# Another order of the same steps on TensorE, ScalarE, VectorE and GpSimd in a gated delta-rule layer

## The diff under test

Only the four lists of steps change; every step is kept and none is added. On TensorE and ScalarE the four `at` steps come ahead of most of `gcb`; the K turns, Q projections and `eg` steps change places. `qT.1` moves behind the Z projections; `qT.2` and `kq.0` move between `LM.0.1` and `MY.0.0`; `kq.1`, `kq.2`, `kq.3`, `st.0`, `st.1` and `total` change places later on. On VectorE `ss.Q.0` goes between the two flips, the K by Q products and `YX` are spread differently among V's taps, and `below.1` comes before `ye.3`. On GpSimd `pad` (memsets of X and Y1) comes second, `preset` (memsets of Y0 and X) goes from before the masks to between two packs, and `kroot.1` goes ahead.

```diff
--- before.py
+++ after.py
@@ -35,38 +35,38 @@
 
 ORDERS = {
     "tensor": """
-        ba proj.K.0 gc proj.K.1 proj.K.2 at.0 at.1 gcb.0 gcb.1 at.2 proj.K.3 at.3 gcb.2 proj.K.4 gcb.3 proj.K.5
-        proj.K.6 proj.K.7 kT.0 proj.Q.0 kU.0 gram.0.0 gram.0.1 kT.1 kU.1 proj.Q.1 gram.1.0 gram.1.1 kU.2 kT.2
-        gram.2.0 gram.2.1 kT.3 proj.Q.2 kU.3 gram.3.0 proj.Q.3 gram.3.1 proj.Q.4 eg.0 eg.1 eg.2 proj.Q.5
-        proj.Q.6 proj.Q.7 proj.V.0 proj.V.1 proj.V.2 proj.V.3 qT.0 proj.V.4 proj.V.5 proj.V.6 proj.V.7 qT.1
-        proj.Z.0 proj.Z.1 proj.Z.2 proj.Z.3 LM.0.0 LM.0.1 MY.0.0 MY.0.1 kq.0 vT.0.0 qT.2 vT.0.1 kq.1 LM.1.0
-        LM.1.1 LM.0.2 LM.0.3 MY.1.0 MY.1.1 MY.0.2 MY.0.3 kq.2 vT.1.0 LM.1.2 LM.1.3 vT.1.1 MY.1.2 vT.2.0 ye.0
-        vT.2.1 ye.1 MY.1.3 qT.3 kq.3 total st.0 st.1 kS.0 ye.2 eg.3 kS.1 vT.3.0 vT.3.1 yo.0 yo.1 o.0 o.1 ye.3
-        st.2 st.3 kS.2 kS.3 oT.0 oT.1 yo.2 yo.3 o.2 o.3 out.0 oT.2 out.1 oT.3 out.2 out.3""",
+        ba proj.K.0 gc proj.K.1 proj.K.2 at.0 at.1 at.2 at.3 proj.K.3 gcb.0 gcb.1 proj.K.4 proj.K.5 gcb.2 gcb.3
+        proj.K.6 proj.K.7 proj.Q.0 kT.0 kU.0 kU.1 gram.0.0 proj.Q.1 kT.1 proj.Q.2 gram.0.1 gram.1.0 gram.1.1
+        kT.2 kU.2 kU.3 gram.2.0 gram.2.1 kT.3 proj.Q.3 gram.3.0 gram.3.1 eg.0 eg.1 proj.Q.4 proj.Q.5 proj.Q.6
+        proj.Q.7 eg.2 proj.V.0 proj.V.1 proj.V.2 proj.V.3 proj.V.4 qT.0 proj.V.5 proj.V.6 proj.V.7 proj.Z.0
+        proj.Z.1 proj.Z.2 proj.Z.3 qT.1 LM.0.0 LM.0.1 qT.2 kq.0 MY.0.0 MY.0.1 LM.1.0 vT.0.0 vT.0.1 LM.0.2 LM.1.1
+        LM.0.3 kq.1 kq.2 MY.0.2 MY.1.0 MY.0.3 MY.1.1 LM.1.2 LM.1.3 vT.1.0 ye.0 vT.1.1 vT.2.0 MY.1.2 vT.2.1 ye.1
+        kq.3 st.0 MY.1.3 st.1 qT.3 total eg.3 kS.0 kS.1 ye.2 yo.0 vT.3.0 yo.1 vT.3.1 o.0 o.1 ye.3 st.2 st.3 kS.2
+        kS.3 oT.0 oT.1 yo.2 yo.3 o.2 o.3 out.0 oT.2 out.1 oT.3 out.2 out.3""",
     "scalar": """
-        xnT gates proj.K.0 proj.K.1 proj.K.2 at.0 at.1 gcb.0 at.2 proj.K.3 at.3 gcb.1 gcb.2 proj.K.4 gcb.3
-        silu_set silu.K.0 proj.K.5 proj.K.6 silu.K.1 silu.K.2 proj.K.7 silu.K.3 silu.K.4 proj.Q.0 kT.0 kC.0 kU.0
-        kU.1 proj.Q.1 kT.1 silu.K.5 kC.1 silu.K.6 silu.K.7 kT.2 kU.2 kC.2 kT.3 kU.3 kC.3 proj.Q.2 proj.Q.3
-        proj.Q.4 pack.3.0 xp exp_set eg.0 proj.Q.5 proj.Q.6 proj.Q.7 proj.V.0 proj.V.1 kroot.0 silu_set silu.Q.0
-        silu.Q.1 tap.2.0 proj.V.2 proj.V.3 silu.Q.2 tap.2.1 tap.2.2 tap.2.3 silu.Q.3 proj.V.4 proj.V.5 exp_set
-        eg.1 eg.2 egl kroot.1 qT.0 proj.V.6 proj.V.7 tap.2.4 tap.2.5 tap.2.6 silu_set z.0 tap.2.7 z.1 z.2 z.3
-        silu.Q.4 place.3 place.2 LM.0.0 LM.0.1 qT.1 silu.Q.5 silu.Q.6 MY.0.0 silu.V.0 silu.Q.7 silu.V.1 MY.0.1
-        wsum.0 vT.0.0 vT.0.1 qT.2 LM.1.0 LM.1.1 silu.V.2 LM.0.2 LM.0.3 wsum.1 silu.V.3 MY.0.2 MY.1.0 MY.0.3
-        MY.1.1 LM.1.2 silu.V.4 LM.1.3 silu.V.5 vT.1.0 vT.1.1 vT.2.0 MY.1.2 wsum.2 vT.2.1 MY.1.3 st.0 silu.V.6
-        qT.3 st.1 silu.V.7 exp_set eg.3 yo.0 yo.1 vT.3.0 vT.3.1 o.0 o.1 fac.0 st.2 fac.1 st.3 oT.0 oT.1 yo.2
-        yo.3 o.2 fac.2 o.3 fac.3 oT.2 oT.3""",
+        xnT gates proj.K.0 proj.K.1 proj.K.2 at.0 at.1 at.2 gcb.0 proj.K.3 at.3 gcb.1 proj.K.4 proj.K.5 gcb.2
+        gcb.3 silu_set silu.K.0 silu.K.1 proj.K.6 silu.K.2 silu.K.3 proj.K.7 proj.Q.0 kT.0 kU.0 kU.1 proj.Q.1
+        kC.0 silu.K.4 silu.K.5 silu.K.6 kT.1 kC.1 silu.K.7 kT.2 kU.2 kC.2 kU.3 kT.3 kC.3 xp proj.Q.2 pack.3.0
+        proj.Q.3 proj.Q.4 proj.Q.5 exp_set kroot.0 eg.0 silu_set silu.Q.0 proj.Q.6 proj.Q.7 proj.V.0 proj.V.1
+        tap.2.0 silu.Q.1 silu.Q.2 silu.Q.3 exp_set eg.1 proj.V.2 tap.2.1 tap.2.2 egl proj.V.3 proj.V.4 tap.2.3
+        tap.2.4 proj.V.5 proj.V.6 eg.2 kroot.1 silu_set qT.0 z.0 silu.Q.4 proj.V.7 tap.2.5 silu.Q.5 silu.Q.6
+        tap.2.6 z.1 z.2 z.3 tap.2.7 place.3 place.2 LM.0.0 LM.0.1 qT.1 silu.V.0 MY.0.0 MY.0.1 silu.V.1 qT.2
+        LM.1.0 vT.0.0 vT.0.1 silu.V.2 LM.0.2 LM.0.3 silu.V.3 wsum.0 LM.1.1 MY.0.2 wsum.1 MY.0.3 MY.1.0 MY.1.1
+        silu.V.4 silu.V.5 LM.1.2 LM.1.3 vT.1.0 silu.Q.7 vT.1.1 vT.2.0 vT.2.1 MY.1.2 wsum.2 st.0 st.1 MY.1.3 qT.3
+        silu.V.6 silu.V.7 exp_set eg.3 yo.0 vT.3.0 yo.1 vT.3.1 o.0 o.1 fac.0 st.2 fac.1 st.3 oT.0 oT.1 yo.2 yo.3
+        o.2 fac.2 o.3 fac.3 oT.2 oT.3""",
     "vector": """
         xnT gate_ins gates gc proj.K.0 proj.K.1 proj.K.2 proj.K.3 proj.K.4 proj.K.5 proj.K.6 proj.K.7 knorm.0
         gram.0.0 gram.0.1 knorm.1 gram.1.0 gram.1.1 knorm.2 gram.2.0 gram.2.1 knorm.3 gram.3.0 gram.3.1 pack.3.1
-        pack.3.3 blocks sub.0.62 flip.1 flip.0 proj.V.0 proj.V.1 proj.V.2 YX.0.0 kq.0 kq.1 YX.0.1 proj.V.3
-        proj.V.4 proj.V.5 kq.2 YX.0.2 YX.0.3 proj.V.6 proj.V.7 ye.0 ye.1 kq.3 total kS.0 kS.1 ss.Q.0 ye.2 ss.Q.1
-        below.0 digits.0 fac.0 ye.3 fac.1 ss.Q.2 o.0 o.1 kS.2 kS.3 below.1 digits.1 fac.2 o.2 ss.Q.3 fac.3 o.3
+        pack.3.3 blocks sub.0.62 flip.1 ss.Q.0 flip.0 proj.V.0 proj.V.1 ss.Q.1 kq.0 proj.V.2 proj.V.3 proj.V.4
+        YX.0.0 ss.Q.2 kq.1 kq.2 YX.0.1 YX.0.2 proj.V.5 proj.V.6 proj.V.7 YX.0.3 ye.0 kq.3 ye.1 kS.0 kS.1 total
+        below.0 ye.2 digits.0 fac.0 below.1 ye.3 fac.1 o.0 o.1 kS.2 kS.3 ss.Q.3 digits.1 fac.2 o.2 fac.3 o.3
         below.2 digits.2""",
     "gpsimd": """
-        clear fours rows.0 rows.1 rows.2 rows.3 preset masks.0 masks.1 masks.2 masks.3 consts pad proj.Q.0
-        proj.Q.1 pack.0.0 pack.0.1 pack.0.2 pack.0.3 pack.1.0 pack.1.1 pack.1.2 pack.1.3 pack.2.0 pack.2.1
-        pack.2.2 pack.2.3 pack.3.2 proj.Q.2 proj.Q.3 proj.Q.4 proj.Q.5 proj.Q.6 kroot.0 proj.Q.7 place.0 kp.0
-        lift.0 lift.1 kp.1 kp.2 kroot.1 place.1 kp.3""",
+        clear pad fours rows.0 rows.1 rows.2 rows.3 masks.0 masks.1 masks.2 consts masks.3 proj.Q.0 proj.Q.1
+        pack.0.0 pack.0.1 pack.0.2 preset pack.0.3 pack.1.0 pack.1.1 pack.1.2 pack.1.3 pack.2.0 pack.2.1
+        pack.2.2 pack.2.3 pack.3.2 proj.Q.2 proj.Q.3 proj.Q.4 proj.Q.5 kroot.0 kroot.1 proj.Q.6 proj.Q.7 lift.0
+        place.0 place.1 lift.1 kp.0 kp.1 kp.2 kp.3""",
     "sync": """
         small load.K.0 load.K.1 load.K.2 load.K.3 load.Q.0 wo.0 load.Q.1 load.Q.2 wo.1 load.Q.3 load.V.0
         load.V.1 load.V.2 load.V.3 load.Z.0 load.Z.1 load.Z.2 load.Z.3 ffn.0 ffn.1 ffn.2 wo.2 wo.3""",
```

## The computation

```python
# x: 4 sequences of 256 tokens, 256 wide; 16 heads of 128; chunks of 64
qkvz = layernorm(x) @ W_qkvz                      # q, k, v, z for each head
b_gate, a = layernorm(x) @ W_ba
q, k, v = silu(causal_conv4(q, k, v))             # four taps for each channel
beta, g = sigmoid(b_gate), -exp(A_log) * softplus(a + dt_bias)
q, k = l2norm(q) * dk**-0.5, l2norm(k)
decay = exp(gc_i - gc_j) for i >= j               # gc: running sum of g
inv = inverse(I + strict_lower(k_beta k^T * decay))
u, w = inv @ v_beta, inv @ (k_beta * exp(gc))
out_i = (q_i * exp(gc_i)) S + lower(q_i k_i^T * decay) (u_i - w_i S)
S = S * exp(g_last) + (k_i * exp(g_last - gc_i))^T (u_i - w_i S)
core = norm_weight * rmsnorm(out) * silu(z)
x = x + layernorm(core @ W_out)
x = x + layernorm(ffn(layernorm(x)))              # ternary weights: scale * (-1, 0, 1)
```

## The kernel as it stood

| what | value |
|---|---|
| time, median of 3 | 153.57 us (153.56 to 154.71) |
| span of the profiled execution, slowest core | 151.9 us (all cores: 150.7 to 151.9) |
| TensorE busy | 138.2 us, 91% |
| VectorE busy | 123.4 us, 81% |
| ScalarE busy | 114.8 us, 76% |
| GpSimd busy | 73.6 us, 48% |
| chain that ended last | PE 52%, DVE 29%, ACT 10%, issue 4%, DMA 2% |

### Profiler output for the unedited kernel

How to read it: one execution, slowest core, us unless ns; L and a number is a source line. 1 busy time by engine, 2 the same in 40 slices (tenths; PEclk the granted TensorE clock), 3 DMA queues, 4 the chain that set the end, 5 groups by cost and what they waited for, 6 DMA issues and landing times.

```text
span 151.9 us, 3290 instructions; the slowest of 8 cores (150.7 to 151.9 us)
## 1 busy us (share of the span) xinstructions
PE 138.2 (91%) x1092; PEld 121.7 (80%) x1092; DVE 123.4 (81%) x321; ACT 114.8 (76%) x342; POOL 73.6 (48%) x119
## 2 busy tenths in 40 slices
PE   7889998897999999999579999999989999998980
PEld 7779785696898888843179999999989999887970
DVE  0637998899889899999999799998389795797653
ACT  3133899999885569999899999899968755514661
POOL 7733999869986999999940650610030000000000
PEclk9999999999999999999965999999999999999999
DMA  5780842643104445451039850000044000000000
GB/s 112 247 290 12 263 154 70 211 140 94 44 4 138 145 152 167 134 170 69 0 88 321 227 201 0 4 0 0 0 142 140 0 6 0 0 0 0 4 0 35
DMA packets 3888, 14.38 MB, mean 95 GB/s; under 512 B 416, under 2 KB 928, under 8 KB 3488
## 3 DMA queue, kind: packets, MB, share of 16 engines
q1 hardware_dynamic: 3872, 14.17, 29.9%
HBM read 14.04 MB, written 0.13 MB: 93 GB/s over the span
## 4 chain that ended last, share of the span: by engine, by line
PE 52%; DVE 29%; ACT 10%; issue 4%; DMA 2%; DVEq 0%; ACTq 0%
PE work L615 12%; PE pair L615 11%; DVE pair L1124 7%; DVE prod L1120 7%; PE proj L615 6%; PE proj L793 5%; PE proj L581 4%; DVE Lneg L1250 3%; PE work L633 3%; DMA x_sb<-in_x 2%; PE work L822 2%; ACT chan_k L875 2%; PE work L688 2%; ACT Lneg L970 2%; DVE chan_k L349 2%
## 5 line engine op out<-in xcount | busy, mean ns | idle before, releaser
L581 PE MATMUL proj<-yo,w_raw 128*128 128x256 f32 (+1 forms) x192 | 37.8, 347 | 1.5 <-DVE chan_k L349 1.4
L581 PEld LDWEIGHTS proj<-yo,w_raw 128*128 128x128 f32 x192 | 31.4, 190 | 6.1 <-DVE chan_k L349 2.4
L349 DVE SCALAR_TENSOR_TENSOR chan_v<-raw_v,small,chan_v 128x255 f32<-128x255 f32 (+2 forms) x48 | 20.4, 495 | 0.1
L349 DVE SCALAR_TENSOR_TENSOR chan_k<-proj,small,chan_k 128x255 f32<-128x255 f32 (+2 forms) x48 | 19.0, 472 | 1.2 <-ACT chan_k L875 1.1
L444 POOL TENSOR_TENSOR chan_q<-chan_q,shifted 128x256 f32<-128x256 f32 x24 | 17.5, 728 | 1.9
L467 POOL TENSOR_TENSOR chan_q<-chan_q,eg 128x512 f32<-128x512 f32 x4 | 5.6, 1394 | 26.0 <-PE pair L633 12.6
L439 POOL TENSOR_TENSOR shifted<-raw_q,small 128x256 f32<-128x256 f32 x24 | 14.7, 613 | 0.0
L1124 DVE TENSOR_TENSOR pair<-prod,pair 128x31 f32<-128x31 f32 (+15 forms) x31 | 10.7, 346 | 1.1
L1120 DVE TENSOR_TENSOR prod<-lb,pair 128x31 f32<-128x31 f32 (+15 forms) x31 | 10.5, 338 | 1.1
L875 ACT ACTIVATE chan_k<-proj,small 128x256 f32<-128x256 f32 x16 | 6.6, 474 | 3.6 <-PE proj L581 3.6
L581 PE MATMUL proj<-w_raw,yo 128*128 128x512 f32 x16 | 7.6, 605 | 1.2 <-ACT zs L1020 1.1
(11 more groups left out here) (283 smaller groups left out, 391.7 us busy)
## 6 DMA issues: line engine op xcount, KB each, us to landing
w_raw<-in_w_pieces SPq DMA_DIRECT2D x16, 512.0 KB, 4.1
ffn_raw<-in_w_ffn SPq DMA_DIRECT2D x3, 1024.0 KB, 11.2
w_o<-in_w_out SPq DMA_DIRECT2D x4, 512.0 KB, 5.2
x_sb<-in_x SPq DMA_DIRECT2D x1, 256.0 KB, 3.5
small<-in_small SPq DMA_DIRECT2D x1, 144.5 KB, 3.3
out<-x_sb SPq DMA_DIRECT2D x1, 128.0 KB, 2.0
```

The costliest lines, as they stand in the source:

```text
L349: engine.scalar_tensor_tensor(out=acc, in0=src, scalar=w_conv[:, s, h, TAPS - 1 - back:TAPS - back], in1=acc, op0=ALU.mult, op1=ALU.add).t ...
L581: ins = pe.matmul(ps, a, b, start=(i == 0), stop=(i == len(terms) - 1))
```

## A guess before measuring

With no work removed, it took waits on the path, in three stages, as all that could change. Terms 0.7 + 0.9 - 0.2 + 0.3 - 0.2 = 1.5 us gave 152.1 us; it predicted 152.0, range 150.2 to 153.9 us.

## Measured

Run time went up by 7.3%.

The kernel after takes 164.94 us (164.70 to 165.46), the kernel before 153.51 us (153.13 to 154.71): a ratio of 1.0725, 95% interval 1.0693 to 1.0757. The prediction was 152.0 us in a range of 150.2 to 153.9. The profiled execution spans 163.2 us on its slowest core, and the cores lie far apart: 155.7 us on core 4, 163.2 us on cores 3 and 5, where they had spanned 150.7 to 151.9 us.

What follows compares the result with a forecast made beforehand.

Steps and rivals of the forecast that it cites:

- that no engine's work changes: Whole kernel: no engine is removed any work, so only waiting on the path to the end can change; no size.
- small allowance for memsets between the packs: VectorE's K taps: up to 1.14 us gain cut to 0.7, as ScalarE is nearly full and GpSimd has memsets there.
- The clock: TensorE's low-clock stretches (0.82 and 0.79 granted): denser work may shorten them; counted as 0.3 us gained.
- First stage: VectorE's K taps: ScalarE serves K's projections 4 and 5 before VectorE asks, shrinking gaps; 0.7 us gained.
- The filled wait: TensorE's 1.0 us wait for evicted joins: qT.2 and kq.0 move into it from gapless work; about 0.9 us gained.
- The turn of Q behind Z's projections: qT.1 in TensorE's wait for the first flip: awaits the last Z eviction, may delay the first join; 0.2 us lost.
- new waits in the state steps: State steps: the order of VectorE's products and weight comparisons may create new waits; 0.2 us lost.
- The rival named as strongest: VectorE's new order makes TensorE wait about 3 us between 79.4 and 111 us; 155 us; slower by over 1%: 0.12.

## Afterwards

### Why the prediction was wrong

It forecast 152.0 us (1% faster); the kernel took 164.94 us, 7.2% slower than the 153.51 us of before.

**The main cause is GpSimd's new order**, at two places where its instructions block VectorE's on the path. With `pad` (GpSimd's memsets of X and Y1) moved to second place alone the old kernel took 158.80 us, 5.3 more. With only the end of GpSimd's list in the new order, where four copies of inverted blocks stand in a row ahead of its first product, the old kernel took 158.32 us, 4.8 more. Together that is 10.1 of the 11.4 us. In the other direction, the changed kernel with `pad` put back took 160.72 us, and with the four copies cut from 32x1024 to 32x32 as well (which leaves out most of what the joins need), 154.45 us.

**The step that failed is the first: that no engine's work changes, so that only waiting can change.** With it GpSimd was taken for an engine whose moves count only if it comes late. The prediction had a small allowance for memsets between the packs and nothing for instructions of VectorE that take longer. The text on the change ahead of it names `pad`, `preset` and `kroot.1` and leaves out the new order of GpSimd's copies, which the diff has and which cost 4.8 us by itself. In the trace the two normalizing instructions of VectorE took 2.59 us beside the memsets of X and Y, 0.92 without them. V's first 12 taps (VectorE's steps of V's convolution) took 8.91 us beside four copies and a product of GpSimd; where GpSimd held its copies back they took 4.76 us. One tap alone took 1.25 us beside a copy of 1.12 us. An instruction that is stretched like this shows no idle time, so no view of waits lists it; it shows in the mean duration. That mean, for V's taps on the page, rose from 495 to 560 ns, and the time that all 48 took from 20.4 to 23.3 us.

This is the rule of the Trainium skill, SBUF — State Buffer, section Who interferes with whom: VectorE and GpSimd share a pair of ports as an exclusive lock, taken by a `tensor_scalar` in a two-port mode, and on the reading side by a VectorE instruction with two inputs in SBUF against a GpSimd instruction that reads SBUF. The trace agrees: a tap reads `raw_v` and `chan_v`, both in SBUF, and took 1.25 us beside a copy; the normalizing instructions are `tensor_scalar` and were held by memsets. In which mode those ran no row shows. The substitution, whose instructions have one operand in PSUM, took 25.6 us from block transpose to flip in both kernels, under GpSimd's taps of Q; no run has it without them.

**The clock was counted as a gain of 0.3 us and was a loss, the largest on the slowest cores.** Behind TensorE's 2.23 us without work on core 5 the clock fell, and the mean granted from 6 to 18 us was 0.72, a mixture of 1.2 and 2.4 GHz; behind the 4.1 us it was 0.52 from 91 to 105 us, nearly all at 1.2 GHz. On core 4, with a wait of 1.64 us and the same one of 4.1 us, it was 1.00 and 0.91 at the same stages. The change made core 4 4.0 us longer (151.7 to 155.7) and core 5 11.3 us (151.9 to 163.2), and 6.7 us of the difference lie in the two stages with the low clock (2.5 and 4.2). The metric takes the slowest of eight cores, so it pays for the clock in full. The Trainium skill, TensorE: Matmul & The Clock Gate, Part 1, says that the clock of an idle array is halved; the trace agrees that both low stretches lie behind waits. Behind the first wait the rows part the cores: where the normalization met both memsets, TensorE went on at 8.87 us or later instead of 7.87 to 8.02, and the clock fell on all 15 such cores of three kernels, but on only four of the other nine. What decides behind the wait of 4.1 us, the same on cores 4 and 5, is not shown.

**First stage, forecast as 0.7 us gained: the gaps closed as said, but the stage got longer.** VectorE's gaps between K taps fell from 1.14 to 0.67 us, and VectorE was ready for the gathered blocks 33.2 us after its first tap instead of 34.0. Then it waited 1.25 us for GpSimd's packs, as the timelines of GpSimd and of VectorE show (kernel after, core 5):

```profile
46.63 0.95 POOL L520 MEMSET Y<- 128x1024 f32 x1
47.52 0.94 POOL L521 MEMSET X<- 32x1024 f32 x1
53.17 2.12 DVE L1264 STREAM_TRANSPOSE lb<-xm 128x1024 f32<-128x1024 f32 x1 [1.25 <-POOL xm L450]
```

The term came out as 0.5 us lost. The memsets of `preset` (Y0 and X) between the packs, the copies that gather the blocks, take 1.8 us there; that they are the cause was read from the trace and not tried.

**The filled wait, forecast as 0.9 us gained, brought nothing that can be seen.** The turn of Q and the product of K by Q did go into the wait without delaying the join (3.5 us after the first join's start, 3.4 before). But with the copies cut short the way from flip to output matmul was still 54.2 to 55.7 us against 53.8 to 55.2. The earlier product K by Q also lets GpSimd's first product (`kp.0`, Q by its decays) start while V's taps run: with the copies cut short V's first 12 taps took 5.81 us on core 0, where it stood beside them, and 4.77 on core 1, where it came later. Whether that is where the gain went was not tried. The turn of Q behind Z's projections delayed the first join by 0.1 us, where 0.2 was charged. The 0.2 us charged for new waits in the state steps are not seen: from the join's eviction to the output matmul core 4 took 46.4 us, the shortest of before.

**The rival named as strongest, 155 us, saw the right victim and the wrong culprit.** It had TensorE waiting 3 us in the stretch without gaps, through VectorE's order of V's taps and the join's transpose. The wait of 4.1 us came, but with VectorE's new order, `pad` put back and the copies cut short the kernel took 154.45 us: the order wasn't it.

What stays open: 10.1 us by the two parts alone and 10.5 us by the two repairs leave about 1 us of the 11.4, of which the packs' 0.5 us is one part. ScalarE's SiLU of V ahead of the join's eviction is the way by which slow taps reach TensorE in the kernel after. Its share was not isolated, but both runs around it are there: with that order and the collisions cut short 154.45 us, and with the old order and the collisions behind the flips 158.32 us. When GpSimd's copies were only held back until V's first 12 taps were done, the eviction was early, the next 18 taps were slow instead, and the kernel took 163.86 us.

### What to carry to other kernels

Before moving a step of GpSimd into its idle time, look at what VectorE runs at that moment: if that is an instruction with two inputs in SBUF, or a `tensor_scalar` on SBUF, and it lies on the path, it can be stretched (V's taps by about 0.7 of the time of the GpSimd instructions beside it), and GpSimd's free time isn't free. Compare the mean duration of the same instruction in both traces, not only the waits. And price a new wait of TensorE by the core on which the clock falls, not by its own length.

### What the runs showed that had not been expected

- A row of GpSimd instructions and a row of VectorE's alternate: a VectorE instruction lasts about as long as the GpSimd instruction beside it (1.25 us beside 1.12). Five GpSimd instructions (5.7 us in all) cost V's first 12 taps 4.1 us (8.91 against 4.76). Held back they cost the next taps no less: six instructions of GpSimd, 7.6 us in all, made 18 taps 5.4 us longer (12.54 against 7.17). It goes the other way too: with the copies cut short, on core 1, GpSimd's product took 2.43 us and V's 12 taps 4.77.
- In the kernel before GpSimd was kept apart from V's taps by a wait that looked like waste: 6.96 us behind one copy, until the product K by Q (`kq.0`) was there.
- The start of the normalization, against a memset that starts at 5.75 us on every core, went with the clock: on core 4 (start 5.22 us) and core 5 (6.14 us) the two instructions took 2.50 and 2.59 us, but TensorE went on at 7.87 and 8.88 us, at a clock of 1.00 and 0.66 up to 18 us.
- One cause made the eight cores of one launch span 155.7 to 163.2 us, where they had spanned 150.7 to 151.9.
